# Four graph layers fused in one kernel: the bf16 parts of the normalised rows turned by DMA, the first MLP product moved into the weight tiles' PSUM banks, a new table of places

## The chip, the cores and the metric

One core of one Trainium2 chip. The time is device microseconds of one execution of the whole program (16 graphs, four layers each, one launch); what counts is the median of several runs.

## The reference, cut to what matters

16 graphs of 512 nodes with 128 features go through four layers. After each layer the input of the layer is added and the rows are normalised.

```python
x = _layernorm(x + _L0_gnn_ref(x, adj, ...))     # layer 0: attention over 8 heads, then an MLP
x = _layernorm(x + _L1_gnn_ref(x, adj, W, b, a)) # layer 1: graph attention, 4 heads
x = _layernorm(x + _L2_gnn_ref(x, adj, a0..a3))  # layer 2: (x*a) @ x.T by kind of edge, softmax, @ x
x = _layernorm(x + _L3_gnn_ref(x, adj, a_0..a_3))# layer 3: the same again
```

Layer 0, which the change concerns:

```python
normed = layer_norm(x, gamma1, beta1)
qkv = normed.reshape(b_, n_, H, HD).transpose(0, 2, 1, 3)          # H = 8, HD = 16
scores = jnp.einsum('bhqd,bhkd->bhqk', qkv, qkv) * scale
attn = jax.nn.softmax(jnp.where(mask, scores, -jnp.inf), axis=-1)
x = x + jnp.einsum('bhqk,bhkd->bhqd', attn, qkv)...                # heads side by side again
y = layer_norm(x, gamma2, beta2)
return x + jax.nn.gelu(y @ W1 + b1, approximate=False) @ W2 + b2   # W1: 128 x 512, W2: 512 x 128
```

## The kernel before, in words

The work of one graph ("batch" in the code) is a long chain of steps, and several batches are on the chip at once: a batch starts 14 places after the one before it (`START`). Every step has a place, a number relative to its batch's start, in one of the tables at the top of the file (`SCORES`, `WEIGHTS`, `X_PE`, `WHEN_SP`, ...). `course()` sorts all places, and each engine walks through them and issues its own steps in that order. The places therefore fix nothing but the order of the instructions on each engine's queue; when a step runs is decided by semaphores. A step that waits holds up everything behind it on its engine.

The steps that matter here, with the names in the rows below (engines: PE is TensorE, DVE VectorE, ACT ScalarE, POOL GpSimd, SP SyncE, which issues all DMAs):

- *Rows of layer 0.* DVE and POOL normalise `xin` into `qn`; POOL (`q_part`) splits it into three bf16 parts h, m, l in `QP`. PE turns each part, four products of 128x128 against the identity into bank X (`turn_part`, L1107), ACT copies it out of PSUM into `qTh`, `qTm`, `qTl` (`evacuate`, L689), and SP stores it in DRAM (`keep_part`, L397). Twelve DMAs (`stack`, L407) read the parts back as the stacked operands `stL` and `stR` of the head scores.
- *Scores of heads, unit A* (L1030): 32 bf16 products of 128x512 into the three S banks; DVE takes each tile's row maxima (L820). When four heads are done, POOL splits the maxima in three (`split`), PE turns them (`m0`, `m1`, L1113), ACT copies them to `mT`, and SP writes them as three rows of `stR` (`max_rows`, L424).
- *Weights of heads* (L1046, L1047): scores less maxima in one product and the turned mask in a second, into the two T banks; ACT takes the exponential out of T (L669). The mask is turned by DMA (`turn_mask`, L414). `OA` is the product with the values (L1067), `OT` its copy, and `oa0`, `oa1` are the turns of its halves into X (L1099).
- *MLP.* DVE and POOL normalise (`combine_a`, `ln2`), ACT writes `yn`, PE turns it into X (`yT`). Four products of 128x512 with `w1s` (`ff`, L1119) go into X one after another; ACT adds the bias on the way out (L715), and one Gelu runs over all 2048 columns (`gelu`, L693). `ff2` (L1126) multiplies by `w2s`. Meanwhile POOL's `add_up` makes the residual sum, and with it `xin` of that batch comes free for the load of a later one (`load_x`, L391).
- *Layers 1 to 3, units B, C, D:* scores into S, DVE (L830, L838) and ACT (L658) make exponentials in `Y`, PE turns them into the T banks (L1052), ACT copies them out (L671), and PE multiplies with the values into `OR` (L1077 for B, L1089 for C and D).

Bank X is one PSUM bank: each of its 19 uses in a batch waits until the one before it was read. S is a ring of three banks, T one of two: a tile is written when the tile two before it has been read by ACT (`weights`).

The instructions that load an activation table on ACT stand in the program where the function changes: before the Gelu, and before the exponential that follows it.

## Time and profile before

| | us |
|---|---|
| median of 3 runs | 1421.71 (1420.12 to 1422.26) |
| the profiled execution: its own time | 1422.09 |
| its span, from the first to the last instruction | 1420.2 |
| PE busy | 1287.5 (91%) |
| ACT busy | 1104.0 (78%) |
| DVE busy | 1031.7 (73%) |
| POOL busy | 615.5 (43%) |
| granted PE clock, share of full speed | 0.983 |

Busy is the time in which at least one instruction of an engine was in flight. Matmuls overlap, so the cost of one in a row of them is the distance from its start to the next start, and not its own duration. An engine's idle time is put down to whatever released the instruction that ended it.

### The profile page before, as it was taken

What the parts mean: (1) busy time and instruction counts of PE and PEld (TensorE: products, weight loads), DVE (VectorE), ACT (ScalarE), POOL (GpSimd) and SP (SyncE); (2) the same over time, 40 slices, a digit from 0 to 9 for tenths busy, and PEclk for the clock granted to TensorE, in tenths of its full rate; (3) what the DMA queues carried; (4) which work ended last, traced back from release to release, by engine and by line L of the source; (5) the groups of instructions that cost most, each with busy time, mean ns of one, the idle gap of its engine ahead of it and who ended that gap; (6) DMA issues with size and microseconds to landing.
All of it is one profiled execution on the core that took longest, in us unless ns stands there. A gap on an engine that the chain in (4) does not pass through costs nothing. (4 is left out here: it accounts for less than half of the span.)

```text
span 1420.2 us, 28084 instructions
## 1 busy us (share of the span) xinstructions
PE 1287.5 (91%) x9166; PEld 729.3 (51%) x9166; DVE 1031.7 (73%) x2977; ACT 1104.0 (78%) x2321; POOL 615.5 (43%) x858
## 2 busy tenths in 40 slices
PE   0787989999999999999999999999999999988764
PEld 0223345555555565555546565555546555646552
DVE  5655758787877969787777969787878869474742
ACT  1256787979797988979797978979797978877742
POOL 5244344263726455362726355362736333342221
PEclk9999999999999999999999999999999999999997
DMA  6634241413242431423232422324142410100000
GB/s 118 123 95 112 49 76 52 83 54 65 78 76 76 71 85 38 80 65 69 64 76 76 79 76 50 68 65 89 50 69 80 68 47 2 41 14 9 9 16 9
DMA packets 119636, 89.57 MB, mean 63 GB/s; under 512 B 46016, under 2 KB 102976, under 8 KB 119488
## 3 DMA queue, kind: packets, MB, share of 16 engines
q1 hardware_dynamic: 119488, 87.73, 28.1%
q8 instruction: 76, 1.25, 0.4%
q14 instruction: 72, 0.59, 0.1%
HBM read 63.84 MB, written 14.68 MB: 55 GB/s over the span
## 5 line engine op out<-in xcount | busy, mean ns | idle before, releaser
L820 DVE CUSTOM_DVE_ANT_0 spill<-S,bias 128x512 bf16<-128x512 f32 x512 | 336.1, 684 | 143.5 <-PE S L1030 143.4
L669 ACT ACTIVATE PT<-T 128x512 f32<-128x512 f32 x512 | 297.0, 601 | 120.9 <-PE T L1047 118.5
L830 DVE CUSTOM_DVE_ANT_0 Y<-S,bias 128x512 f32<-128x512 f32 x384 | 256.5, 688 | 155.0 <-PE S L1030 154.4
L658 ACT ACTIVATE Y<-Y 128x512 f32<-128x512 f32 x384 | 281.9, 741 | 34.5 <-DVE Y L838 34.4
L1052 PE MATMUL T<-identf,Y 128*128 128x128 f32 x1536 | 235.8, 282 | 24.9 <-ACT Y L658 13.2
L671 ACT ACTIVATE PT<-T 128x512 f32<-128x512 f32 x384 | 228.1, 615 | 36.2 <-PE T L1052 33.7
L1052 PEld LDWEIGHTS T<-identf,Y 128*128 128x128 f32 x1536 | 174.1, 143 | 142.5 <-ACT PT L671 85.6
L838 DVE SCALAR_TENSOR_TENSOR Y<-Y 128x2052 f32<-128x2052 f32 x96 | 221.1, 2303 | 1.5
L1030 PE MATMUL S<-stR,stL 96*128 96x512 bf16 x512 | 184.4, 393 | 22.5 <-DMA stR<-query_parts 19.9
L1046 PE MATMUL T<-stR,stL 99*128 99x512 bf16 x512 | 198.2, 387 | 5.8 <-ACT PT L671 1.9
L1047 PE MATMUL T<-mask,identh 128*128 128x512 bf16 x512 | 196.9, 385 | 0.0
L1089 PEld LDWEIGHTS OR<-x,PT 128*128 128x128 f32 x1024 | 134.8, 196 | 12.6 <-ACT PT L671 1.2
L1067 PE MATMUL OA<-PT,VA 128*32 128x512 f32 x1024 | 136.4, 605 | 3.9 <-ACT PT L669 3.6
L1089 PE MATMUL OR<-x,PT 128*128 128x128 f32 x1024 | 137.5, 279 | 0.0
L1030 PE MATMUL S<-xT,xaT 128*128 128x512 f32 x256 | 128.8, 620 | 3.5 <-ACT xT L689 3.2
L554 POOL CAST MP<-mxA 128x16 bf16<-128x16 f32 x32 | 6.3, 196 | 252.4 <-DVE mxA L820 252.4
L1046 PEld LDWEIGHTS T<-stR,stL 99*128 99x128 bf16 x512 | 50.2, 98 | 109.1 <-ACT PT L669 46.8
L1030 PEld LDWEIGHTS S<-stR,stL 96*128 96x128 bf16 x512 | 49.2, 99 | 98.3 <-DVE mxA L820 38.8
L1030 PE MATMUL S<-st1R,st1L 96*128 96x512 bf16 x256 | 91.7, 384 | 5.5 <-DMA st1R<-lpl 2.9
L326 POOL TENSOR_SCALAR xo<-OC,ln_out_mv,ln_out_rs 128x128 f32<-128x128 f32 x64 | 90.9, 1430 | 3.1 <-POOL ln_out_rs L312 3.0
L658 ACT ACTIVATION_READ_ACCUMULATOR Y<-Y 128x1 f32 x384 | 83.6, 218 | 0.0
L1030 PEld LDWEIGHTS S<-xT,xaT 128*128 128x128 f32 x256 | 44.9, 194 | 56.9 <-issue 30.6
(136 smaller groups left out, 1921.4 us busy)
## 6 DMA issues: line engine op xcount, KB each, us to landing
adji<-in_adj SPq DMA_DIRECT2D x16, 1024.0 KB, 5.8
adjj<-in_adj SPq DMA_DIRECT2D x16, 1024.0 KB, 5.9
stL<-query_parts SPq DMA_DIRECT2D x96, 128.0 KB, 4.5
stR<-query_parts SPq DMA_DIRECT2D x96, 128.0 KB, 6.8
xin<-in_x SPq DMA_DIRECT2D x16, 256.0 KB, 3.6
layer_result<-x SPq DMA_DIRECT2D x16, 256.0 KB, 2.5
out<-xo SPq DMA_DIRECT2D x16, 256.0 KB, 5.8
query_parts<-qTh SPq DMA_DIRECT2D x16, 128.0 KB, 1.7
```

Source lines behind the costliest of these rows:

```text
L658: act.activation(y, y, ACT.Exp, bias=Y[n % 2][:, i, N:N + 1], scale=-1.0, accum_out=total).then_inc(s_exp, 1)
L669: act.activation(dst, src, ACT.Exp, scale=D0 ** -0.5).then_inc(s_weighed, 1)
L671: act.activation(dst, src, ACT.Copy).then_inc(s_weighed, 1)
L820: dve.tensor_tensor_reduce(out=spill[:, n % NT, :], in0=src, in1=bias0[b % 2][:, i, :], scale=1.0, scalar=-3e38, op0=ALU.add, op1=ALU.max, ...
L830: dve.tensor_tensor_reduce(out=Y[r % 2][:, i, 0:N], in0=src, in1=bias1[b % 2][:, rows, :], scale=-1.0, scalar=3e38, op0=ALU.add, op1=ALU.m ...
L838: dve.scalar_tensor_tensor(out=Y[p][:, :, :], in0=Y[p][:, :, :], scalar=0.2, in1=Y[p][:, :, :], op0=ALU.mult, op1=ALU.min).then_inc(s_leak, 1)
L1030: pe.matmul(S[n % RING_S][:, :], lhsT, rhs, start=True, stop=True).then_inc(s_score, 1)
L1046: pe.matmul(dst[:, :], stL[b % 2][:, h, P * j:P * (j + 1)], stR[b % 2][:, h, :], start=True, stop=False)
L1047: pe.matmul(dst[:, :], identh[:, :], mask0[b % 2][:, j, :], start=False, stop=True).then_inc(s_weigh, 1)
L1052: ins = pe.transpose(dst[:, P * j:P * (j + 1)], Y[r % 2][:, i, P * j:P * (j + 1)], identf[:, :])
L1067: ins = pe.matmul(OA[W0 * h:W0 * (h + 1), :], VA[b % 3][:, j, GROUP * g + h, :], PT[n % 2][:, h, :], start=(j == 0), stop=(j == NT - 1))
L1089: ins = pe.matmul(OR[:, D * i:D * (i + 1)], PT[n % 2][:, i, P * j:P * (j + 1)], (x2 if kind == "C" else x3)[:, j, :], start=(j == 0), stop ...
```

## The change

Four things are edited:

1. `turn_part` on PE and the three copies on ACT go. SP issues four DMA transposes instead, one per 128 nodes, from `QP` straight into one tile `qT` that holds the three parts side by side (`turn_parts`). They wait until POOL has written the last part, and until the store of the batch before has read `qT`.
2. The three stores of a part become one of all three (`keep_parts`), which waits for the four turns.
3. The four products with `w1s` become a unit "F" of the weight stream: they are written into the two T banks, in turn with the other weight tiles, and ACT takes the Gelu with the bias straight out of PSUM, 512 columns at a time (`weigh`). `ff`, `gelu` and their places go. `ff2` waits for the last of the four. The table load stays in front of the first Gelu, and the next one in front of the exponential that follows.
4. All places are new, so the order of steps differs on every engine.

The tables are cut to two lines here, the rest of the diff is whole where it changes a step:

```diff
 WEIGHTS = {
...
+    ("F", 0): (25.26953125, 25.580078125, 25.708984375, 25.724609375),
 }
 WHEN_SP = {
-    "load_x": -16.8125, "load_adj": -15.5625, "keep0": -8.875, "keep1": -3.375, "keep2": -3.3125, "stack": -2.4375,
-    "mask": -5.5, "mrow0": 6.9375, "mrow1": 12.1875, "load_adj1": 18.875, "lstack": 32.9375, "save": 41.5,
-    "store": 68.9375,
+    "load_x": -15.375, "load_adj": -12.9375, "turn": -10.375, "keep": -4.25, "stack": -0.875, "mask": 1.0625,
+    "mrow0": 5.375, "mrow1": 14.375, "load_adj1": 19.8125, "lstack": 29.8125, "save": 55.9375, "store": 58.875,
 }
...
-        qT = {s: sb(f"qT{s}", [P, N], bf16) for s in "hml"}
+        qT = sb("qT", [P, 3, N], bf16)
...
-            def keep_part(k, b):
-                sp.wait_ge(s_xfree, turned("q" + "hml"[k], b))
+            def turn_parts(b):
+
+                sp.wait_ge(q_v.sem, q_v.upto(b, 7))
+                if b:
+                    sp.wait_ge(s_part, 16 * b)
+                for t in range(NT):
+                    sp.dma_start_transpose(qT[:, :, P * t:P * (t + 1)],
+                                           QP[:, t, :, :].rearrange("p k d -> p (k d)")).then_inc(s_qturn, 16)
+
+            def keep_parts(b):
+                sp.wait_ge(s_qturn, 16 * NT * (b + 1))
                 if b >= 2:
                     sp.wait_ge(s_stack, 16 * STACK_LOADS * (b - 1))
-                sp.dma_start(parts_dram[b % 2, k, :, :], qT["hml"[k]][:, :]).then_inc(s_part, 16)
+                sp.dma_start(parts_dram[b % 2].rearrange("s p n -> p s n"), qT[:, :, :]).then_inc(s_part, 16)
 
             def stack(b):
-                sp.wait_ge(s_part, 16 * 3 * (b + 1))
+                sp.wait_ge(s_part, 16 * (b + 1))
...
                     if b:
-                        pool.wait_ge(s_x, turned("ql", b - 1))
+                        pool.wait_ge(s_qturn, 16 * NT * b)
...
             def weigh(kind, k, b, i):
 
-                n, tile = UNIT_RANK[(kind, k), b], T_RANK[((kind, k), i), b]
+                tile = T_RANK[((kind, k), i), b]
+                if kind == "F":
+                    if i == 0:
+                        act.wait_ge(s_cv, 4)
+                        if b:
+                            act.wait_ge(s_x, turned("w2", b - 1))
+                    act.wait_ge(s_weigh, tile + 1)
+                    act.activation(hpre[:, i, :], T[tile % RING_T][:, :], ACT.Gelu, bias=b1c[:, i:i + 1]).then_inc(s_weighed, 1)
+                    return
...
-            def gelu(b):
-                act.wait_ge(s_xfree, turned("f3", b))
-                act.activation(hpre[:, :, :], hpre[:, :, :], ACT.Gelu).then_inc(gelu_v.sem, 1)
-
...
-                        act.activation(hpre[:, c, :], X[:, :], ACT.Identity, bias=b1c[:, c:c + 1]).then_inc(s_xfree, 1)
...
-                for s in "hml":
-                    if (b := on(at, X_ACT["q" + s])) is not None:
-                        if b:
-                            act.wait_ge(s_part, 16 * 3 * b)
-                        evacuate("q" + s, b, qT[s][:, :], Xh)
...
             def weights(kind, k, b, i):
...
+                if kind == "F":
+                    if i == 0:
+                        pe.wait_ge(s_cv, 4)
+                        pe.wait_ge(s_xfree, turned("yT", b))
+                    pe.matmul(dst[:, :], w1s[:, P * i:P * (i + 1)], yT[:, :], start=True, stop=True).then_inc(s_weigh, 1)
                     return
...
-            def turn_part(b, k):
-                pe.wait_ge(q_v.sem, q_v.upto(b, 2 * k + 3))
-                if n := X_RANK["q" + "hml"[k], b]:
-                    pe.wait_ge(s_xfree, n)
-                for t in range(NT):
-                    ins = pe.transpose(Xh[:, P * t:P * (t + 1)], QP[:, t, k, :], identh[:, :])
-                ins.then_inc(s_x, 1)
-
...
             def ff2(b):
                 pe.wait_ge(s_xfree, X_RANK["w2", b])
-                pe.wait_ge(gelu_v.sem, gelu_v.upto(b, 1))
+                pe.wait_ge(s_weighed, weighted("F", 0, b))
```

The places move instructions on every engine. The first place is PE in a steady batch, from the turn of `yn` on, with the MLP's first product (`w1s`). T<-identf,Y are turns of exponentials, S<-stR head scores, S<-st1R scores of layer 1, OR<-PT,VB its values. Before:

```order
L1099 MATMUL X<-identf,yn 128x128 x4
L1052 MATMUL T<-identf,Y 128x128 x4
L1030 MATMUL S<-stR,stL 128x512
L1030 MATMUL S<-st1R,st1L 128x512
L1119 MATMUL X<-yT,w1s 128x512
L1030 MATMUL S<-st1R,st1L 128x512
L1030 MATMUL S<-stR,stL 128x512
L1030 MATMUL S<-st1R,st1L 128x512
L1077 MATMUL OR<-PT,VB 32x128 x16
L1030 MATMUL S<-stR,stL 128x512
L1030 MATMUL S<-st1R,st1L 128x512
L1030 MATMUL S<-stR,stL 128x512
```

The other three products with `w1s` follow further on, and `w2` comes 42 rows after the turn of `yn`. The same place with the change:

```order
L1124 MATMUL X<-identf,yn 128x128 x4
L1077 MATMUL T<-identf,Y 128x128 x4
L1048 MATMUL S<-stR,stL 128x512
L1048 MATMUL S<-st1R,st1L 128x512
L1072 MATMUL T<-yT,w1s 128x512
L1048 MATMUL S<-st1R,st1L 128x512
L1072 MATMUL T<-yT,w1s 128x512
L1102 MATMUL OR<-PT,VB 32x128 x16
L1072 MATMUL T<-yT,w1s 128x512 x2
L1048 MATMUL S<-xT,xaT 128x512
L1077 MATMUL T<-identf,Y 128x128 x4
L1138 MATMUL X<-w2s,hpre 128x128 x16
```

`w2` now comes 11 rows after the turn of `yn`. Two rows further on, behind one more turn of Y, comes the first head score of the batch after the next.

The second place is SP's queue in a steady batch (what a row waits for stands behind it). Before, from the first store of a part to the stack's loads:

```order
L397 DMA query_parts<-qTh 128x512 [waits s_stack,s_xfree]
L424 DMA stR<-mT 1x16x128 [waits s_weigh,s_xfree]
L424 DMA stR<-mT 1x16x128 x2
L414 DMA_TRANSPOSE mask<-bias 128x4x128 [waits s_weigh,b0_done]
L414 DMA_TRANSPOSE mask<-bias 128x4x128 x3
L397 DMA query_parts<-qTm 128x512 [waits s_stack,s_xfree]
L397 DMA query_parts<-qTl 128x512 [waits s_stack,s_xfree]
L391 DMA xin<-in_x 128x4x128 [waits sum_v]
L407 DMA stL<-query_parts 16x8x512 [waits s_weigh,s_score,s_part]
L407 DMA stL<-query_parts 16x8x512 x5
L407 DMA stR<-query_parts 16x8x512 x6
```

The same with the change:

```order
L468 DMA out<-xo 128x4x128 [waits ln_out_done]
L416 DMA_TRANSPOSE qT<-QP 128x3x128 [waits s_part,q_v]
L416 DMA_TRANSPOSE qT<-QP 128x3x128 x3
L450 DMA stR<-mT 1x16x128 [waits s_weigh,s_xfree]
L450 DMA stR<-mT 1x16x128 x2
L403 DMA adjj<-in_adj 128x4x512 [waits b1_done]
L423 DMA query_parts<-qT 128x3x512 [waits s_stack,s_qturn]
L408 DMA xin<-in_x 128x4x128 [waits sum_v]
L433 DMA stL<-query_parts 16x8x512 [waits s_weigh,s_score,s_part]
L433 DMA stL<-query_parts 16x8x512 x5
L433 DMA stR<-query_parts 16x8x512 x6
```

The turns of `qT` stand ahead of the first maxima rows (`stR<-mT`) and behind the store of a finished batch (`out`); the mask's turns have moved behind the stack. At the start of the program the mask's turns stood between the stores of the first and the second part; now the parts' turns stand there, and the mask's come after the constants.

## Rows read from the trace of the kernel before

**Rows 1.** Windows, 2nd to 12th batch's `w2`: us; busy PE, PEld, DVE, ACT, POOL; clock; DMA; GB/s.
```profile
272.60:1064.80 792.20, 780.87 (x5722) 448.43 (x5721) 632.40 (x1851) 683.90 (x1451) 390.45 (x531) 1.00 0.31 70
```
**Rows 2.** Timeline, PE: start, us, what; `w2` of two batches, six batches apart.
```profile
272.59 3.73 PE L1126 MATMUL X<-w2s,hpre 128*128 128x128 f32 x32
...
747.90 3.73 PE L1126 MATMUL X<-w2s,hpre 128*128 128x128 f32 x32
```
**Rows 3.** Waits of PE in the stretch of rows 1: us in total, times, longest.
```profile
PE X L1099 <- ACT yn L320: 4.9, 10, 0.5
PE T L1052 <- ACT PT L671: 3.6, 10, 0.4
```
**Rows 4.** Groups of instructions, whole run: busy us, mean ns | idle before, releaser.
```profile
L1107 PE MATMUL X<-identh,QP 128*128 128x128 bf16 x192 | 20.1, 232 | 20.1 <-POOL QP L521 17.7 <-POOL QP L545 2.4
L689 ACT ACTIVATE qTh<-X 128x512 bf16<-128x512 bf16 x16 | 9.6, 600 | 38.8 <-PE X L1107 38.8
L715 ACT ACTIVATE hpre<-X,b1c 128x512 f32<-128x512 f32 x64 | 48.1, 752 | 4.4 <-PE X L1119 4.3
L693 ACT ACTIVATE hpre<-hpre 128x2048 f32<-128x2048 f32 x16 | 30.6, 1911 | 0.2
L693 ACT ACT_TABLE_LOAD x16 | 20.5, 1283 | 0.3
L658 ACT ACTIVATE Y<-Y 128x512 f32<-128x512 f32 x384 | 281.9, 741 | 34.5 <-DVE Y L838 34.4
```
**Rows 5.** Timeline, PE, two pieces of a steady batch.
```profile
702.83 1.07 PE L1067 MATMUL OA<-PT,VA 128*32 128x512 f32 x8
703.82 0.66 PE L1052 MATMUL T<-identf,Y 128*128 128x128 f32 x4
704.31 0.39 PE L1107 MATMUL X<-identh,QP 128*128 128x128 bf16 x4
704.54 0.38 PE L1030 MATMUL S<-st1R,st1L 96*128 96x512 bf16 x1
704.76 0.38 PE L1046 MATMUL T<-stR,stL 99*128 99x512 bf16 x1
...
739.14 1.03 PE L1119 MATMUL X<-yT,w1s 128*128 128x512 f32 x2
740.01 0.38 PE L1046 MATMUL T<-stR,stL 99*128 99x512 bf16 x1
```
**Rows 6.** The start: timeline, POOL and SP; DMA issues (KB, us to landing); a group.
```profile
17.05 0.61 POOL L545 CAST QP<-qn 128x512 bf16<-128x512 f32 x1
...
15.62 5.24 SPq L414 DMA_TRANSPOSE mask<-bias  x4
...
23.42 2.70 SPq L407 DMA_DIRECT2D stL<-query_parts  x6
...
query_parts<-qTl SPq DMA_DIRECT2D x16, 128.0 KB, 1.8
...
mask<-bias SPq DMA_TRANSPOSE x64, 2.5
...
L820 DVE CUSTOM_DVE_ANT_0 spill<-S,bias 128x512 bf16<-128x512 f32 x512 | 336.1, 684 | 143.5 <-PE S L1030 143.4
```
**Rows 7.** Timeline, PE, POOL, SP, a steady batch; the loads' landing; all `query_parts` DMAs.
```profile
713.44 0.60 PE L1099 MATMUL X<-identf,OT 128*128 128x128 f32 x4
...
746.59 0.38 PE L1030 MATMUL S<-stR,stL 96*128 96x512 bf16 x1
...
722.47 1.28 POOL L582 TENSOR_TENSOR sumx<-sumx,xin 128x512 f32<-128x512 f32 x1
...
724.27 3.03 SPq L407 DMA_DIRECT2D stL<-query_parts  x6
...
stR<-query_parts SPq DMA_DIRECT2D x96, 128.0 KB, 6.8
...
DMA to landing us min/median/max: 1.7/5.0/9.6
```

More of the change, by code:

```diff
@@ L45 @@
 SCORES = {
[9 rows of a table removed]
+    ("A", 0): (-0.66015625, 0.9453125, 0.982421875, 1.876953125),
+    ("A", 1): (-0.396484375, 2.83203125, 5.05859375, 5.107421875),
+    ("A", 2): (-0.01953125, 1.767578125, 1.783203125, 4.814453125),
+    ("A", 3): (0.166015625, 0.380859375, 3.373046875, 5.201171875),
+    ("A", 4): (0.306640625, 4.087890625, 9.900390625, 9.96484375),
+    ("A", 5): (-0.021484375, 0.033203125, 3.375, 9.822265625),
+    ("A", 6): (4.212890625, 8.396484375, 8.8125, 9.513671875),
+    ("A", 7): (7.7265625, 8.158203125, 9.572265625, 10.86328125),
@@ new lines @@
+    ("A", 1): (9.154296875, 9.560546875, 9.681640625, 9.822265625),
+    ("A", 2): (13.955078125, 14.03515625, 14.29296875, 14.37109375),
+    ("A", 3): (14.90625, 14.9609375, 15.875, 16.05859375),
+    ("A", 4): (16.896484375, 17.3828125, 17.3984375, 18.345703125),
+    ("A", 5): (18.580078125, 18.595703125, 18.83984375, 18.88671875),
+    ("A", 6): (19.171875, 19.1875, 19.267578125, 19.283203125),
+    ("A", 7): (19.8671875, 20.103515625, 20.443359375, 21.787109375),
+    ("B", 0): (36.14453125, 36.20703125, 36.380859375, 36.51953125),
@@ L273, in adj_resnorm_kernel @@
         cA_v, cA_r, x1_v = steps("cA_v", 1), steps("cA_r", 2), steps("x1_v", 1)
-        gelu_v, sum_v, lp_v = steps("gelu_v", 1), steps("sum_v", 2), steps("lp_v", 5)
+        sum_v, lp_v = steps("sum_v", 2), steps("lp_v", 5)
         cB_v, cB_r = steps("cB_v", 1), steps("cB_r", 1)
@@ L478, in _ @@
                         max_rows(b, g)
-                for k in range(3):
-                    if (b := on(at, WHEN_SP[f"keep{k}"])) is not None:
-                        keep_part(k, b)
+                if (b := on(at, WHEN_SP["turn"])) is not None:
+                    turn_parts(b)
+                if (b := on(at, WHEN_SP["keep"])) is not None:
+                    keep_parts(b)
                 if (b := on(at, WHEN_SP["stack"])) is not None:
@@ L661, in weigh @@
             def weigh(kind, k, b, i):
-                n, tile = UNIT_RANK[(kind, k), b], T_RANK[((kind, k), i), b]
+                tile = T_RANK[((kind, k), i), b]
[7 more added lines that the diff above has]
+                    return
+                n = UNIT_RANK[(kind, k), b]
                 if i == 0 and n >= 2:
@@ L708, in _ @@
                     evacuate("yT", b, yT[:, :], X[:, :])
-                for c in range(FC):
-                    if (b := on(at, X_ACT[f"f{c}"])) is not None:
-                        act.wait_ge(s_cv, 4)
-                        if c == 0 and b:
-                            act.wait_ge(s_x, turned("w2", b - 1))
-                        act.wait_ge(s_x, turned(f"f{c}", b))
-                        act.activation(hpre[:, c, :], X[:, :], ACT.Identity, bias=b1c[:, c:c + 1]).then_inc(s_xfree, 1)
-                if (b := on(at, WHEN_ACT["gelu"])) is not None:
-                    gelu(b)
                 if (b := on(at, X_ACT["x1T"])) is not None:
@@ L1154, in _ @@
                     turn("yT", b, yn)
-                for c in range(FC):
-                    if (b := on(at, X_PE[f"f{c}"])) is not None:
-                        ff(b, c)
                 if (b := on(at, X_PE["w2"])) is not None:
@@ L1172, in _ @@
                     turn("xT3", b, x3)
-                for k in range(3):
-                    if (b := on(at, X_PE["q" + "hml"[k]])) is not None:
-                        turn_part(b, k)
                 if at == FOLD:
```

59 lines of the change are left out of this document (36 added, 23 removed), and 30 rows, old and new, of tables (EXPS, HEAD_VALUES, SCORES, WEIGHTS).

## The prediction

> **What bounds the kernel now.** I read the windows first. In the 792 us between the second and the twelfth batch's `w2` product TensorE is busy 780.9 us, DVE 632, ScalarE 684, GpSimd 390 [rows 1]: a reader should see one full engine and three with 14% or more to spare. Batches pass at TensorE's pace: `w2` starts at 272.59 and, six batches later, at 747.90, so one batch takes 79.2 us [rows 2]. Time is therefore gained by work that TensorE no longer does, or by waits of TensorE that go; a microsecond saved on ScalarE counts only where TensorE was waiting for it. Of waits little is on record: 11.3 us of idle in those ten batches (the window less its busy time [rows 1]), of which 4.9 before the turn of `yn` and 3.6 before the turns of the weights `Y` [rows 3].
>
> **The turns of the three parts leave TensorE.** The profile lists 192 products of 128x128 with 20.1 us busy [rows 4], but matmuls overlap in that account. The stride tells the cost: the four of one part start at 704.31 and the next product starts at 704.54 [rows 5], 0.23 us for a group. There are 3 x 16 = 48 groups. The six of the first two batches stand where TensorE waits anyway; 42 x 0.23 = **9.7 us** come off the path. ScalarE loses three copies a batch, 9.6 us for 16 of one kind [rows 4], 28.7 us in all, and the Gelu over 2048 columns, 30.6 us [rows 4], while the four bias copies (0.752 us each) become four Gelus of the same size. I price a Gelu like the copy that it replaces; 59 us less on ScalarE is worth nothing by itself, since ScalarE had 108 us to spare in those ten batches [rows 1].
>
> **The first MLP product moves from bank X into the two T banks.** It adds no product. What it changes is who waits. The third product writes the bank of the first, so it waits for the first Gelu. Behind the first product TensorE now has a score, the second product and a `VB` value group: 0.22 + 0.87 + 1.0 = 2.1 us by the strides of [rows 5] (the value group is priced like the `OA` group, 0.99). ScalarE needs a table load, 1.283, and a Gelu, 0.752: 2.04 us [rows 4], if it is there in time; one exponential, 0.741 and the read of its sum, stands ahead of the load. So the new wait lies between 0 and about 0.95 us a batch; I take 0.25, nearer to none because TensorE spends another 0.9 us between the turn of `yn` and the first product. Before, the table load, the long Gelu and the next load stopped the T copies too, and that is where the 0.36 us wait for `PT` comes from [rows 3]. Old waits of 0.85 us a batch against new ones of 0.25 and some 0.3 for the `Y` tiles behind the Gelus: 0.3 a batch less, 14 batches, **4 us**. Its ends: all 11.3 us of the stretch and as much in proportion for 14 batches gone (16 us gained), or 0.7 a batch added (10 us lost).
>
> **SP's queue.** Three stores of a part become one, and four DMA turns come in. Four turns of `mask` took 5.24 us of SP at the start [rows 6]; `qT` is three quarters of that in columns, so 3.9 to 5.24; I take 5.24. In a steady batch they stand behind `out` and ahead of the maxima rows `stR<-mT`, of `keep`, of the next `xin` and of the twelve `stack` loads. The scores of a batch need the stack, and the new places put the first of them right behind the `w2` of the batch two earlier. Two lengths race there, both counted from the turn of the second half of heads (`OT`), at 713.44 [rows 7]. The loads: that turn is followed by `add_up`, which ends at 723.75, `xin` waits for it, the first stack load goes out at 724.27, the second six take as long as the first, so the last starts about 729.8, and lands 6.8 later [rows 7]: 23.1 us after the turn. TensorE, by the new order: three turns into X and five into T at 0.49, eight pairs of mask products at 0.44, 14 bf16 scores at 0.22, two `OA` and two `VB` groups at 1.0, four MLP products and a full-precision score at 0.87 [rows 5], and `w2` at 3.57, its 3.73 [rows 2] less the overlap of 0.16 that the others show: 3.9 + 3.5 + 3.1 + 4.0 + 4.4 + 3.6 = 22.5 us, plus the waits on the way, 0.5 before `yn` [rows 3] and 0.25 at the Gelu: 23.2. Before, that score came at 746.59 [rows 7], 33 us after the turn. So 10 us of cover shrink to none; I price the wait at 0, and keep the other end for a rival.
>
> A row and a rule stand against each other here. The row: on TensorE a group of four turns took 0.23 us, while a DMA turn takes 1.3 us of SP, a quarter of those 5.24, and lands 2.5 us after its issue [rows 6]. By the row the exchange pays only where nobody waits for the landing. The Trainium skill, *VectorE: DVE Perf Modes*, "Rules for kernel authors", says to turn 128x128 on TensorE if the result may go to PSUM, and its section "The three transpose paths" gives 390 ns there and 1309 ns by DMA; were 192 turns all on the path, its figures would make the kernel 176 us slower (an estimate from that page).
>
> **The start.** The last part of batch 0 is ready at 17.66, and the stack went out at 23.42 [rows 6]. Now: four turns issued by 22.9, the last landed by about 24.1, one store of 384 KB (2.5 us, between the 1.8 of a third of it and three times that), `xin`: 27.0, so 3.6 us later. Then 22 scores instead of 16 precede the first maxima, six more at 0.68 on DVE [rows 6]: 4.1. The first weights so come 7.7 us later. Ten scores instead of 16 and eight weight tiles instead of twelve then stand before the second maxima: most of it comes back. I take **1.5 us** lost; ends 0 and 7.7. The drain keeps its chain; 0, with 5 us either way.
>
> **The sum.** The profiled execution took 1422.1 us (span 1420.2, 1.9 around it), 0.4 above the median of 1421.7. 1422.1 - 9.7 - 4 + 1.5 = 1409.9: I forecast **1410 us**, 1400 to 1418 as this case's own range.
>
> **The rivals.**
> - *Late stack, slower.* If the stack's landing loses the race of [rows 7], TensorE stands still once in each batch, behind `w2`. It decides from the point where the chain is longer than the 23.2 us that TensorE needs. Landings of up to 9.6 us are on record [rows 7]: a chain 2.8 longer costs 14 x 2.8 = 39 us; half of it costs 20. 1410 + 20 = **1430**, up to 1449. For it: GpSimd runs `add_up` behind other batches' steps, and SP now carries 4 us more. Against: [rows 3] names no load among TensorE's waits, and by the working above the two lengths are level.
> - *Nothing is gained.* The DMA turn is what batch 0 waits for, and its 7.7 us at the start are never made up, while old waits are only exchanged for new ones: 1422.1 - 9.7 + 7.7 = **1420**. That is the skill's rule at work in the one place where the turn is surely on the path; its other turns are covered, as far as [rows 7] can tell. For it: after the start TensorE has no slack to catch up in.
> - *More is gained.* All idle of the full stretch goes, 16 us in place of 4, and the start costs nothing: 1422.1 - 9.7 - 16 = **1396**; with 5 to 8 us from a better fill and drain, 1388. For it: ScalarE is 59 us lighter and no part waits for bank X.
> - That the change doesn't do what it says is ruled out by the order: no `QP` product is left on TensorE, and the four MLP products write T.
>
> **How the numbers follow.** Forecast 0.45, more gained 0.20, nothing gained 0.12, late stack 0.23. A measurement of this kernel tells 0.2%, 2.8 us, from no change. Forecast and more gained lie below 1419: faster 0.65; same 0.12; slower 0.23. The range runs from 1388 to 1434: it takes in the two middle cases whole, leaves out the far ends of the best (0.07) and of the late stack (0.12).
>
> **What would show it.** Right: no `QP` products; a period of 78 to 78.6 us between `w2` starts; ScalarE busy near 1045 us; TensorE's idle before the MLP's third product under 0.3 us. The race: idle before S of the `stR` scores released by a landing of `query_parts`, once a batch, would show the slower rival; none, and a period under 77.5, the better one. Wrong altogether would be a bound elsewhere: maxima rows landing late behind the DMA turns, seen as TensorE waiting before the first mask products of a batch, or a period above 80 us.

## The result, and the profile after

The changed kernel takes 1371.43 us (median of 4 runs, 1366.47 to 1377.98), the kernel before 1421.89 us in the same comparison: a ratio of 0.965, 95% interval 0.9602 to 0.9698. The forecast was 1410 us in a range from 1388 to 1434: the sign was right, the gain was four times the forecast's, and the time lies below the range.

The page's busy times and its granted clock in 40 slices, for the changed kernel (span 1376.1 us, the longest of its four runs; its own time is 1377.98):

```profile
PE 1245.9 (91%) x8871; PEld 724.0 (53%) x8974; DVE 1040.2 (76%) x2977; ACT 1064.0 (77%) x2257; POOL 603.3 (44%) x858
...
PEclk9999999999999999999999999999999999999986
```

In the stretch below the granted clock of TensorE is full, the 1.00 in the row, as it is in [rows 1]. Ahead of it and behind it the clock drops for short stretches from 2.4 to 1.2 GHz in both kernels: from 120 to 190 us, where TensorE is busy for 59 of the 70 us here and for 62 before, its mean is 0.93 here and 0.96 before, and at the end the last two slices show it. Next the same windows as [rows 1] and the timeline rows of `w2` six batches apart, which answer to [rows 2]. Batches are counted from 0, as in the code, so the stretch runs from batch 2's `w2`, the third in time, to batch 12's:

```profile
261.60:1019.00 757.40, 751.33 (x5533) 447.20 (x5602) 637.76 (x1850) 660.92 (x1411) 381.38 (x531) 1.00 0.38 78
```

```profile
261.56 3.74 PE L1138 MATMUL X<-w2s,hpre 128*128 128x128 f32 x32
...
715.60 3.74 PE L1138 MATMUL X<-w2s,hpre 128*128 128x128 f32 x32
```

Ten batches take 757.4 us where they took 792.2: 75.7 us a batch in place of 79.2, 34.8 us in these ten. What start and end give can't be read from `w2`, since the new order moves it forward within its batch: it stands 7.8 us behind the turn of `yn`, before 21.2. That turn serves as the mark instead, here that of batch 2, first before, then with the change:

```profile
251.38 0.66 PE L1099 MATMUL X<-identf,yn 128*128 128x128 f32 x4 [0.49 <-ACT yn L320]
...
253.78 0.65 PE L1124 MATMUL X<-identf,yn 128*128 128x128 f32 x4
```

So the start loses 2.4 us. From batch 12's turn of `yn` (1043.6 before, 1011.2 now) to the end of the span it is 376.6 us before and 364.9 now: the end, with three more batches in it, gains 11.7. Together 34.8 - 2.4 + 11.7 = 44.1, the difference of the two spans. (The medians lie 50.5 apart; the profiled run of the changed kernel is the slowest of its four.) TensorE is still the one full engine; ScalarE has 23 us less to do in the ten batches, VectorE 5 more.

What TensorE waits for in that stretch, by the list of waits, is one line where [rows 3] had two others:

```profile
PE S L1048 <- DMA stR<-query_parts: 0.7, 2, 0.5
```

The waits for `yn` and `PT` are gone: 8.5 us of recorded idle in ten batches. But 34.8 us were gained, and the turns' own length is 7 of them. **The rest does not stand in the list of waits of either kernel.** It stands under TensorE's busy time, and the timeline shows it. Two pieces of the kernel before, on PE (start, length, what, idle before it with its releaser):

```profile
567.38 0.38 PE L1030 MATMUL S<-stR,stL 96*128 96x512 bf16 x1
568.25 0.66 PE L1099 MATMUL X<-identf,yn 128*128 128x128 f32 x4 [0.49 <-ACT yn L320]
...
576.06 0.38 PE L1046 MATMUL T<-stR,stL 99*128 99x512 bf16 x1
576.28 0.38 PE L1047 MATMUL T<-mask,identh 128*128 128x512 bf16 x1
577.02 0.66 PE L1052 MATMUL T<-identf,Y 128*128 128x128 f32 x4 [0.36 <-ACT PT L671]
```

A score of 512 columns is on record with 0.38 us, but the next product can start 0.22 us after it, as 576.06 and 576.28 show. So a stall of up to 0.16 us behind a bf16 product leaves no idle at all, and a longer one is told 0.16 short: the turn of `yn` starts 0.87 us after the score, 0.65 late, and its row says 0.49. I took the stride from every product to the next over seven steady batches and subtracted the usual stride of its kind (0.22 bf16, 0.43 for half a full-precision product, 0.11 for a turn). What is left over is 4.6 us a batch before and 2.1 now, about half of the latter being switches between kinds of product that both kernels have. That is 2.5 us a batch, 0.7 more are the turns themselves, and 0.3 of the 3.5 hang on how finely the usual strides are taken (with 0.218, 0.429 and 0.109 it is 5.7 and 2.9, and nothing is left over).

Where did they stand? Three places of the kernel before hold 1.4 us a batch: 0.65 us before the turn of `yn`, and 0.25 and 0.52 before two turns of `Y` that start at 575.35 and 577.02 in the batch above. The others are many and short, 0.1 to 0.3 us each. Those two turns wait for copies out of T, and these stand behind `look`, ScalarE's check of the adjacency, and not behind the Gelu, whose table load comes 8 us later. ScalarE before:

```profile
572.66 2.05 ACT L698 ACTIVATE junk<-adji,minus 128x2048 bf16<-128x2048 int32 x1
...
576.31 0.66 ACT L671 ACTIVATE PT<-T 128x512 f32<-128x512 f32 x1
...
584.92 1.28 ACT L693 ACT_TABLE_LOAD   x1
```

From that load to the end of the next one, at 590.9, no product of TensorE is more than 0.1 us late: in the old order the long Gelu stops TensorE hardly at all.

The MLP's stretch with the change, from the turn of `yn` up to the fourth product with `w1s`, on TensorE:

```profile
632.19 0.66 PE L1124 MATMUL X<-identf,yn 128*128 128x128 f32 x4
632.69 0.60 PE L1077 MATMUL T<-identf,Y 128*128 128x128 f32 x4
633.12 0.38 PE L1048 MATMUL S<-stR,stL 96*128 96x512 bf16 x1
633.34 0.38 PE L1048 MATMUL S<-st1R,st1L 96*128 96x512 bf16 x1
633.63 1.10 PE L1072 MATMUL T<-yT,w1s 128*128 128x512 f32 x2
634.56 0.38 PE L1048 MATMUL S<-st1R,st1L 96*128 96x512 bf16 x1
634.78 1.02 PE L1072 MATMUL T<-yT,w1s 128*128 128x512 f32 x2
635.73 1.08 PE L1102 MATMUL OR<-PT,VB 128*32 128x128 f32 x32
636.86 1.98 PE L1072 MATMUL T<-yT,w1s 128*128 128x512 f32 x4
```

and ScalarE beside it:

```profile
634.83 1.28 ACT L697 ACT_TABLE_LOAD   x1 [0.16 <-PE T L1072]
636.12 1.26 ACT L697 ACTIVATE hpre<-T,b1c 128x512 f32<-128x512 f32 x2
638.02 0.69 ACT L697 ACTIVATE hpre<-T,b1c 128x512 f32<-128x512 f32 x1 [0.64 <-PE T L1072]
638.88 0.69 ACT L697 ACTIVATE hpre<-T,b1c 128x512 f32<-128x512 f32 x1 [0.17 <-PE T L1072]
639.59 1.28 ACT L685 ACT_TABLE_LOAD   x1
640.88 0.73 ACT L685 ACTIVATE Y<-Y 128x512 f32<-128x512 f32 x1
```

The third product starts 1.13 us after the start of the value group, 0.12 more than the 1.01 after which products follow the other groups of this kind: the wait for the first Gelu that the forecast put at 0.25 is there and small. From the first table load to the next exponential ScalarE needs 6.05 us; it waits 0.81 us for TensorE in that stretch, TensorE 0.12 for it.

### The profile page after: what moved, and what is told of

Its sections match the earlier page's. It is cut to its first block and busy times, and to the rows that moved or that the text cites. A ratio compares the mean times of both kernels' runs of the same rounds, so it can differ in the third digit from the quotient of the medians.

```text
span 1376.1 us, 27364 instructions
## 1 busy us (share of the span) xinstructions
PE 1245.9 (91%) x8871; PEld 724.0 (53%) x8974; DVE 1040.2 (76%) x2977; ACT 1064.0 (77%) x2257; POOL 603.3 (44%) x858
## 5 line engine op out<-in xcount | busy, mean ns | idle before, releaser
L705 ACT ACTIVATE PT<-T 128x512 f32<-128x512 f32 x512 | 286.8, 595 | 74.0 <-PE T L1066 39.3
L685 ACT ACTIVATE Y<-Y 128x512 f32<-128x512 f32 x384 | 274.6, 717 | 13.4 <-DVE Y L856 13.2
L707 ACT ACTIVATE PT<-T 128x512 f32<-128x512 f32 x384 | 217.3, 591 | 55.3 <-PE T L1077 54.1
L1048 PE MATMUL S<-stR,stL 96*128 96x512 bf16 x512 | 194.6, 399 | 59.4 <-DMA stR<-query_parts 53.0
L1077 PEld LDWEIGHTS T<-identf,Y 128*128 128x128 f32 x1536 | 179.9, 142 | 112.2 <-issue 46.8
L1066 PE MATMUL T<-mask,identh 128*128 128x512 bf16 x409 | 156.9, 384 | 0.0
L1114 PEld LDWEIGHTS OR<-x,PT 128*128 128x128 f32 x1024 | 127.5, 196 | 10.2 <-ACT PT L707 2.3
L1114 PE MATMUL OR<-x,PT 128*128 128x128 f32 x1024 | 130.3, 279 | 1.1 <-ACT PT L707 1.1
L1048 PE MATMUL S<-xT,xaT 128*128 128x512 f32 x256 | 123.5, 606 | 1.8 <-ACT xT L725 1.7
L325 POOL TENSOR_SCALAR ln_x_ve<-ln_x_mv 128x4 f32<-128x4 f32 x32 | 20.6, 645 | 204.1 <-DVE ln_x_mv L318 204.1
L685 ACT ACTIVATION_READ_ACCUMULATOR Y<-Y 128x1 f32 x384 | 74.7, 195 | 0.0
L1102 PE MATMUL OR<-PT,VB 128*32 128x128 f32 x2048 | 70.0, 278 | 2.7 <-ACT PT L707 2.6
```

Of the source, the lines that this page charges most:

```text
L685: act.activation(y, y, ACT.Exp, bias=Y[n % 2][:, i, N:N + 1], scale=-1.0, accum_out=total).then_inc(s_exp, 1)
L705: act.activation(dst, src, ACT.Exp, scale=D0 ** -0.5).then_inc(s_weighed, 1)
L707: act.activation(dst, src, ACT.Copy).then_inc(s_weighed, 1)
L1048: pe.matmul(S[n % RING_S][:, :], lhsT, rhs, start=True, stop=True).then_inc(s_score, 1)
L1066: pe.matmul(dst[:, :], identh[:, :], mask0[b % 2][:, j, :], start=False, stop=True).then_inc(s_weigh, 1)
L1077: ins = pe.transpose(dst[:, P * j:P * (j + 1)], Y[r % 2][:, i, P * j:P * (j + 1)], identf[:, :])
```

## The experiments

All eighteen runs, with the period (a tenth of the time from batch 2's to batch 12's `w2`) and the first `w2`, both read off the timeline of PE. "Old" and "new" are the tables of places. The first `w2` compares kernels whose MLP stands at like places only, since `w2` itself moves within its batch.

| run | places | parts turned by | MLP's first product | period, us | first `w2`, us | median, us | ratio to before |
|---|---|---|---|---|---|---|---|
| before | old | TensorE | X | 79.2 | 126.3 | 1421.9 | 1 |
| changed | new | DMA | T | 75.7 | 123.9 | 1371.4 | 0.965 (0.9602 to 0.9698) |
| old_places_q | old | DMA | X | 78.8 | 140.8 | 1433.8 | 1.0094 (1.0068 to 1.0119) |
| old_places_f | old | TensorE | T | 93.8 | 128.1 | 1630.6 | 1.1465 |
| old_places_both | old | DMA | T | 92.4 | 138.9 | 1633.5 | 1.1496 |
| old_places_f_block | old | TensorE | T, in a block | 86.4 | 126.9 | 1528.5 | 1.0781 |
| old_places_both_block | old | DMA | T, in a block | 86.1 | 141.6 | 1535.7 | 1.0833 |
| old_places_f_own_block | old | TensorE | T, new places | 85.8 | 124.8 | 1517.8 | 1.0681 |
| before_four_places | old, four moved | TensorE | X | 79.4 | 131.8 | 1433.2 | 1.0076 (1.0057 to 1.0095) |
| new_places_f | new | TensorE | T | 77.7 | 117.0 | 1389.8 | 0.9781 (0.9759 to 0.9803) |
| new_places_f_turns_moved | new | TensorE | T | 77.2 | 114.9 | 1385.0 | 0.9744 (0.9716 to 0.9771) |
| new_places_q | new | DMA | X | 88.5 | 133.2 | 1559.3 | 1.0986 |
| new_places_none | new | TensorE | X | 90.2 | 123.7 | 1566.4 | 1.1038 |
| new_places_q_old_tail | new, MLP old | DMA | X | 95.2 | 136.1 | 1668.0 | 1.1757 |
| after_scalar_load | new | DMA | T | 78.0 | 123.5 | 1404.0 | 0.9874 (0.9859 to 0.9889) |
| after_long_only | new | DMA | T | 77.5 | 124.4 | 1397.7 | 0.9841 (0.9811 to 0.9871) |
| after_load_in_idle | new | DMA | T | 75.7 | 124.7 | 1381.8 | 0.9734 (0.9709 to 0.9759) |
| changed_again | new | DMA | T | 75.7 | 123.7 | 1373.0 | 0.9656 (0.9628 to 0.9683) |
| first_part_by_tensor | new | DMA, batch 0 TensorE | T | 75.7 | 116.7 | 1368.7 | 0.9627 (0.9609 to 0.9645) |
| first_part_by_tensor_again | new | DMA, batch 0 TensorE | T | 75.8 | 118.4 | 1368.5 | 0.9615 (0.9589 to 0.9641) |

Two theories stood at the outset. P: the gain is the new order's. C: it is the code's, by ScalarE's relief. A third, B, came up on the way: the unit in T and the new order only fit each other.

### The code changes in the old order

The code of the change with the tables of before; the new steps take the places of the old ones.

```diff
 WHEN_SP = {
-    "keep0": -8.875, "keep1": -3.375, "keep2": -3.3125,
+    "turn": -6.703125, "keep": -3.375,
 WEIGHTS = {
+    ("F", 0): (25.25, 26.359375, 27, 27.234375),
```

> Places of the kernel before, the parts turned by DMA, the MLP as before. Both theories: the 42 groups of turns on the path at 0.23 us come off and nothing else, 1412 us, a period of 78.5 us. If the copies that ScalarE loses with the turns were what mattered: under 1400 us.

> Places of the kernel before, the parts turned by TensorE and copied by ScalarE as before, the MLP's first product in the T banks with four Gelus of 512 columns. Theory P: 1418 to 1422 us, a period of 79 us. Theory C: 1385 to 1400 us, a period of 76.7 to 77.7 us.

> Both code changes (the parts turned by DMA; the MLP's first product in the T banks with four Gelus), but the places of the kernel before. Theory P (the gain is the new order's: it takes away short waits of TensorE that its busy time hides, and the code changes only take the turns off): about 1422 - 10 = 1412 us, a period of 78.5 us. Theory C (the gain is the code's: ScalarE's long Gelu no longer holds up the copies of T, whatever the order): 1375 to 1390 us, a period of 76 to 76.8 us.

The DMA turns alone take 0.45 us off the period, of the 0.7 us that were expected. But the first `w2` is 14.5 us later, and the whole is 0.94% slower. Part of that is SP's queue at the old places: the parts' turns are issued from 17.84 to 23.04, and the mask's turns then stand ahead of the store of the parts, so that the stack goes out at 31.42 us where it went out at 23.42 [rows 6]. The MLP's unit alone is a disaster that neither theory had, and one group of ScalarE's rows tells why:

```profile
L671 ACT ACT_TABLE_LOAD x62 | 79.5, 1283 | 15.9 <-PE T L1051 15.0
...
L659 ACT ACT_TABLE_LOAD x46 | 59.0, 1283 | 0.9
L679 ACT ACT_TABLE_LOAD x16 | 20.5, 1283 | 0.3
```

Each bias copy ran with the exponentials' table; each Gelu needs its own. At the old places of the four copies, exponentials stand between them: 124 loads where both kernels have 32, and 92 x 1.283 us is 7.4 us of ScalarE's time a batch, where the period grew by 14.6. TensorE's clock has a share in that too: its mean over the ten batches is 0.93 here, where both kernels have 1.00, which by estimate is up to 6.6 us a batch (0.07 of 93.8, reached if TensorE was never idle in the slow stretches). The Trainium skill, *ScalarE: Activation LUTs*, "Rules for kernel authors", says to group functions by table set and to finish one set before switching; the rows agree.

So the four must stand in a block. Two trials, the second at the places that the change itself uses:

```diff
-    ("F", 0): (25.25, 26.359375, 27, 27.234375),
+    ("F", 0): (26.703125, 26.8125, 26.90625, 27.046875),
```

> As the kernel with old places and the four Gelus, but the four products and their Gelus stand as one block between two exponentials of unit B3, so that ScalarE loads tables twice a batch (32 of them in all, not 124); w2 stays at its old place. Theory P (the gain is the order's): 1412 to 1422 us, a period of 78.7 to 79.2 us. Theory C (the gain is the unit's, given a block): 1385 to 1400 us, a period of 76.7 to 77.7 us.

> The same with the parts turned by DMA too. From the run with only the DMA turns in the old places (a period 0.4 us shorter, a start 14 us longer): 6 to 11 us above whatever the kernel with the block alone takes, and a period 0.4 us shorter than its.

```diff
+    ("F", 0): (25.26953125, 25.580078125, 25.708984375, 25.724609375),
```

> Places of the kernel before; the MLP's first product in the T banks with its four Gelus at the places that the change gives them (25.27 to 25.72), a stretch in which the old order has neither an exponential nor a weight of layer 0, so two table loads a batch; w2 and all else as before. The two earlier trials of the unit in the old order loaded tables 7.8 and 3.9 times a batch (124 and 62 of them) and took 15% and 8% longer. Theory P (the rest of the gain is the order's): 1405 to 1422 us, a period of 78.4 to 79.2 us. Theory C (it is the unit's): 1380 to 1395 us, a period of 76.5 to 77.5 us. Theory B (neither alone; the unit and the order only fit each other): above 1425 us, a period over 79.5 us.

The first block had a weight of layer 0 in it, which is an exponential too: 62 loads, 86.4 us. With the DMA turns too it takes 7 us more and 0.3 us a batch less, as expected. The second has 32 loads and is hardly better. TensorE's waits there, over seven batches:

```profile
PE T L1056 <- ACT Y L659: 16.4, 7, 2.3
PE T L1056 <- ACT PT L681: 14.7, 7, 2.5
```

Right behind the block the old order has turns of `Y` on TensorE; their exponentials stand behind the block on ScalarE, and TensorE stands still twice a batch, 2.3 and 2.1 us. And at these waits its clock falls, in every one of the ten batches. Of the two rows of turns of `Y` below, the second starts behind the first wait; eight products took 1.09 us ahead of it and 1.94 behind it. Under them is the window of the slow stretch, with the clock, 0.50, as its third number from the end:

```profile
595.95 1.09 PE L1056 MATMUL T<-identf,Y 128*128 128x128 f32 x8
...
607.88 1.94 PE L1056 MATMUL T<-identf,Y 128*128 128x128 f32 x8 [2.35 <-ACT Y L659]
```

```profile
607.60:617.80 10.20, 7.85 (x53) 5.35 (x54) 3.06 (x5) 9.24 (x21) 0.84 (x4) 0.50 0.01 3
```

The mean clock of the ten batches is 0.96, by the same estimate up to 3.4 us a batch (0.04 of 85.8). Theory C falls for the old order: the unit with its right number of table loads loses 6.5 us a batch there, and theory B has what it asked for, a period over 79.5. How much of the 6.5 is the waits' and how much the clock's was not separated.

### The new order without the code

```diff
-    ("F", 0): (25.26953125, 25.580078125, 25.708984375, 25.724609375),
 X_PE = {
+    "f0": 25.26953125, "f1": 25.765625, "f2": 26.265625, "f3": 26.609375, "w2": 27.5625,
 WHEN_ACT = {
+    "gelu": 26.90625,
```

> The new places and the DMA turns, but the MLP's first product in bank X with four bias copies and one Gelu over 2048 columns; the five places of products and Gelu spread by hand over 1.6 units, w2 half a unit later. Theory P: 1375 to 1388 us, a period of 76 to 76.8 us. Theory C: 1400 to 1412 us, a period of 77.8 to 78.8 us.

> The new places with neither code change (both put back, their places by hand). Theory P: 1390 to 1402 us, a period of 77.8 to 78.5 us. Theory C: 1412 to 1425 us, a period of 79 us or more, like the kernel before.

In a third run the MLP and what follows it have the places of the kernel before again:

```diff
-    "f0": 25.26953125, "f1": 25.765625, "f2": 26.265625, "f3": 26.609375, "w2": 27.5625,
+    "f0": 25.25, "f1": 26.359375, "f2": 27, "f3": 27.234375, "w2": 28.814453125,
```

> The new places and the DMA turns, with the MLP in bank X and its places, w2, lnf and the projection at those of the kernel before, where that order had room for them (the earlier trial pressed them into the new, shorter stretch: 88.5 us a batch). Theory P (the order brings the gain, with either MLP): 76 to 77.5 us a period, 1378 to 1395 us. Theory B (the order's gain needs the unit in T and the early w2): 79 us or more, 1425 us or more.

Theory P falls too: 88 to 95 us a batch. With bank X, its four copies and a long Gelu, `w2` can't come as early as the new order has it; the largest waits on record are for copies out of T (27.2 us in eight batches of new_places_q); those for the bias copies out of bank X are 7.8. The clock falls here too, to a mean of 0.96, 0.96 and 0.92 over the ten batches. The places of the old steps were chosen by hand in these runs, and a better choice may cost less; that the order by itself brings the gain is not shown by any run, and not ruled out for places fitted to the old MLP.

A small repair of the old order, for the waits that the strides show. The four places are those of the turn of `yn`, its copy, the first product with `w1s` and the check of the adjacency (`look`); only the moved places of each line are printed:

```diff
-    "yT": 24.876953125, "f0": 25.25,
+    "yT": 25.21875, "f0": 25.5,
...
-    "yT": 25,
+    "yT": 25.234375,
...
 WHEN_ACT = {
-    "look": -1.994140625,
+    "look": -10.453125,
```

> The kernel before with four places moved and no code changed: the turn of yn and the first w1s product on TensorE three products later, the copy of yT with it, and ScalarE's 2.3 us check of the adjacency (junk) into the stretch where ScalarE idles 3.7 us a batch. Theory P: short waits of TensorE that sit under its busy time go by order alone; by strides the turn of yn waits 0.65 us, the turns behind the check 0.52 + 0.25 us: a period of 77.8 to 78.6 us, 1400 to 1413 us. Theory C: 79 us and 1420 us, since ScalarE stays as full as it was.

The wait for `yn` went, and another grew. Over seven batches the list now has:

```profile
PE T L1052 <- ACT PT L671: 10.1, 14, 1.0
```

that is 1.4 us a batch, and the period is 79.4, where 77.8 to 78.6 was expected by theory P. The first `w2` is 5.5 us later. Moving these places exchanged one wait for ScalarE for another.

### ScalarE's lost work, put back

Now the changed kernel, with work put back on ScalarE that nobody reads, of the kind and length that the change took off: a Gelu over 2048 columns into the scratch tile behind the four, and three copies of 512 columns. The waits that guard the scratch tiles are cut here.

```diff
                     act.activation(hpre[:, i, :], T[tile % RING_T][:, :], ACT.Gelu, bias=b1c[:, i:i + 1]).then_inc(s_weighed, 1)
+                    if i == FC - 1:
...
+                        act.activation(junk[:, :, :], hpre[:, :, :], ACT.Gelu).then_inc(s_spare, 1)
...
+                for s in "hml":
+                    if (on(at, COPY[s]) or 0) > 1:
...
+                        act.activation(spare2[:, :], w1s[:, :], ACT.Copy).then_inc(s_spare2, 1)
```

> The changed kernel with the work put back on ScalarE that it lost, and nothing else: a Gelu over 2048 columns behind the four (into the scratch tile, 1.9 us) and three copies of 512 columns (0.6 us each) where the turned parts were copied, 3.7 us a batch, of which nobody reads anything. Theory C (the gain is ScalarE's relief): 1400 to 1415 us, a period of 77.5 us or more. Theory P (ScalarE has 10 us a batch to spare in the new order): at most 1380 us, a period under 76.2 us.

The second run of this group has the long Gelu and not the copies. The third has the same amount, a copy over 2048 columns for the Gelu, at other places:

```diff
-COPY = {"h": -11.3125, "m": -10.515625, "l": -8.515625}
+LONG = 31.6328125
+COPY = (-9.5, -9.4921875, -9.484375)
```

> The changed kernel with only the spare Gelu over 2048 columns behind the four (1.9 us a batch), without the three copies. Both additions together cost 2.3 us a batch. Theory H (what counts is how long ScalarE holds up the copies and exponentials at one spot): most of it, a period of 77.3 to 77.9 us, 1393 to 1402 us. Theory L (ScalarE's load as a whole counts): about half, a period of 76.6 to 77 us.

> The same 3.7 us a batch of spare work, put where ScalarE idles for 2.0 and 2.1 us in the changed kernel's order: a copy over 2048 columns behind the copy of the first heads, three copies of 512 ahead of the projection's. Theory H: nothing, a period of 75.6 to 76 us, 1368 to 1377 us. Theory L: 77.5 us or more, like the run with the load at the places of the kernel before.

The load behind the Gelus and where the parts' copies stood costs 2.2 us a batch, the long Gelu alone 1.8 of them. The rows of the run with the long Gelu alone, first ScalarE, then TensorE, then TensorE's waits over seven batches:

```profile
571.42 0.69 ACT L698 ACTIVATE hpre<-T,b1c 128x512 f32<-128x512 f32 x1 [0.17 <-PE T L1081]
572.14 1.91 ACT L704 ACTIVATE junk<-hpre 128x2048 bf16<-128x2048 f32 x1
574.07 1.28 ACT L686 ACT_TABLE_LOAD   x1
575.36 0.72 ACT L686 ACTIVATE Y<-Y 128x512 f32<-128x512 f32 x1
```

```profile
577.04 1.88 PE L1057 MATMUL S<-xT,xaT 128*128 128x512 f32 x4
580.11 1.14 PE L1086 MATMUL T<-identf,Y 128*128 128x128 f32 x8 [1.19 <-ACT PT L714]
```

```profile
PE T L1086 <- ACT PT L714: 8.5, 7, 1.2
```

The exponentials behind the Gelu come 1.9 us later, and so do the copies out of `T`. In the new order the check of the adjacency (1.99 us from 576.79) stands between the two as well. TensorE has no free T bank to turn into until the copy is done: 1.2 us recorded at one place, 1.8 by strides. The same 3.7 us of work a batch in ScalarE's two idle stretches costs nothing in the period: 75.7 us a batch, and no wait for ScalarE on TensorE's list. So the amount of ScalarE's work alone does not decide, since it has ten spare microseconds a batch; what decides here is **how long it is held at one spot with TensorE's next products behind it**. (The median of that run, 1381.8, lies 9 to 10 us above the changed kernel's two, and the intervals of the ratios do not meet. Its profiled execution, the fastest of its four, has a span of 1374.7, the changed kernel's period and its end. Where its other executions lose time is not known.)

### The turns, in the new order

The new tables with the parts turned by TensorE and copied by ScalarE as before, at places chosen by hand; in the second run one turn stands 4 us later, behind a copy for which it had waited.

```diff
 X_PE = {
+    "qh": -11.40625, "qm": -10.609375, "ql": -8.609375,
...
-    "qm": -10.609375,
+    "qm": -9.84375,
```

> The new places with the MLP's first product in the T banks, but the three parts turned by TensorE and copied by ScalarE as before (their places chosen by hand: each turn about 5 to 15 us after its part is ready). Both theories: 48 groups at 0.23 us come back, 1371 + 11 = 1382 us, a period of 76.3 us; more than 1390 us would mean that the bank X or ScalarE's three copies cost more than their length.

> The new places and the four Gelus with the parts turned by TensorE, the second part's turn 4 us later than in the first trial, where it waited 0.69 us a batch for the copy of xT. What is left is the turns' own length, 3 x 0.23 us: a period of 76.3 to 76.9 us, 1375 to 1382 us; if ScalarE's three copies are what costs, it stays at 77.3 us or more.

Both lie above what was expected (76.3, then 76.3 to 76.9). The period is 77.2, so the turns and their copies cost 1.4 us a batch here, twice the turns' own 0.7. The three copies as spare work cost 0.4 (78.0 less 77.5). The remaining 0.3 was not followed up.

These runs split the 3.5 us a batch in two steps that were measured: **the new order together with the unit in T takes off 2.0 (79.2 to 77.2), the DMA turns in that order another 1.4 (77.2 to 75.7).** How the 2.0 divide between order and unit is open, since each without the other was slower. The long Gelu's 1.8 is no part of this sum: that is its price behind the four Gelus of the new order, while in the kernel before TensorE was at most 0.1 us late around it.

### The start

In the changed kernel batch 0 waits for the DMA turn. SP of the changed kernel, and below it SP of the kernel in which the three parts of batch 0 alone are turned by TensorE:

```profile
17.60 5.19 SPq L416 DMA_TRANSPOSE qT<-QP  x4
23.99 0.39 SPq L423 DMA_DIRECT2D query_parts<-qT  x1
24.43 0.48 SPq L408 DMA_DIRECT2D xin<-in_x  x1
26.86 2.70 SPq L433 DMA_DIRECT2D stL<-query_parts  x6
```

```profile
15.34 4.07 SPq L428 DMA_DIRECT2D query_parts<-qT  x3
19.45 0.43 SPq L412 DMA_DIRECT2D xin<-in_x  x1
20.85 2.70 SPq L443 DMA_DIRECT2D stL<-query_parts  x6
```

```diff
+                if b == 0:
+                    for k in range(3):
+                        sp.wait_ge(s_ffree, k + 1)
+                        sp.dma_start(parts_dram[0, k, :, :], qT[:, k, :]).then_inc(s_part, 16)
+                    return
...
+            def turn_first(k):
+                pe.wait_ge(q_v.sem, q_v.upto(0, 2 * k + 3))
+                if k:
+                    pe.wait_ge(s_ffree, k)
+                for t in range(NT):
+                    ins = pe.transpose(Xh[:, P * t:P * (t + 1)], QP[:, t, k, :], identh[:, :])
+                ins.then_inc(s_first, 1)
```

> The changed kernel, but the three parts of batch 0 alone are turned by TensorE and copied by ScalarE, with three stores, since the start waits for them; batches 1 to 15 by DMA. With the new places and the turns on TensorE throughout, the stack's loads went out at 20.64 us and w2 of batch 0 at 117.0, in the changed kernel at 26.86 and 123.9. If the DMA turn sets the start: w2 of batch 0 at 117 to 119, 1363 to 1368 us, 5 to 7 us below the changed kernel. If the start is made up later: 1369 to 1373 us.

> The changed kernel as it is, for a comparison on one chip with the next run: 1366 to 1378 us, w2 of batch 0 at 123 to 125 us, a period of 75.6 us.

> The three parts of batch 0 by TensorE, the rest by DMA, beside the changed kernel on the same chip. If the 7 us at the start are kept to the end: 5 to 9 us below the run beside it, w2 of batch 0 at 116 to 118. If they are made up later, or are within what the clock of start and end varies: within 3 us of it.

On one chip the two lie 4.4 us apart, where 5 to 9 were expected (1368.5 and 1373.0; the intervals of their ratios, 0.9589 to 0.9641 and 0.9628 to 0.9683, overlap a little), the first `w2` 5.3, the last `w2` 5.1, the spans 4.8 apart. What batch 0 loses is kept to the end. The mixed kernel, 0.9615 and 0.9627 of the time before in its two runs, has the lowest medians here.

## Why the prediction was wrong

**The turns: right in length, short in effect.** Three groups a batch at 0.23 us were reckoned; by strides the twelve recorded products of a batch held 0.67 us of the path. But in the old order only 0.45 came off, and in the new one 1.4: that their copies on ScalarE cost another 0.4 a batch at their spots, and that 0.3 more hang on them, was not in the sum.

**The third product's wait: right in kind, a little dear.** 0.25 us a batch was forecast, 0.12 is there.

**SP's race: right, and as close as told.** The timeline of one batch, SP and PE:

```profile
709.55 2.80 SPq L433 DMA_DIRECT2D stR<-query_parts  x6
...
719.17 0.60 PE L1077 MATMUL T<-identf,Y 128*128 128x128 f32 x4
719.61 0.38 PE L1048 MATMUL S<-stR,stL 96*128 96x512 bf16 x1
```

The sixth of these loads went out at 711.92 and landed, by its DMA's record, at 719.46; the score that needs it started at 719.61, the turns' usual stride after the row ahead of it. In ten batches TensorE waited for it twice, 0.7 us. The rival of the late stack did not come true, by 0.15 us in this batch.

**The start: right.** The stack went out 3.4 us later (26.86 against [rows 6]'s 23.42; forecast 3.6). The first weights of heads started at 63.63 us where they started at 54.67, 9.0 later (forecast 7.7), and by batch 2's turn of `yn` 2.4 us of loss were left (forecast 1.5, between 0 and 7.7). By the last experiment the DMA turn costs 5 us at the first `w2`, and these stay. The end, 0 in the forecast, gains what its three batches gain (3 x 3.5) and about 1 us more.

**What failed is the step "Of waits little is on record: 11.3 us of idle in those ten batches"**, and with it the bound of 16 us on what could be gained from them. That idle is the window less a busy time in which each product's end is modelled, 0.38 us where the next may start after 0.22. By strides there were 46 us of stalls and switches in those ten batches, some 35 of them stalls, and 25 of the 46 went. So 780.9 us of 792.2 looked like 1.4% to gain, and 3.5% (34.8 less the turns' 6.7, of 792.2) went in the same stretch beside the turns. The term that this made too small is "0.3 a batch less, 14 batches, 4 us": beside the turns' length 2.8 us a batch went. The Trainium skill, *Perfetto Trace Analysis*, "Identifying the Most-Contended Engine", says that the busy share of matmuls "is not a good measure of how close you are to roofline, because pipelined PE instructions look smaller in the trace". That the busy share misleads agrees with this trace; here it does so the other way, since a product of 0.38 us on record has a stride of 0.22.

**A reading was wrong beside it**: that the table load, the long Gelu and the next load are "where the 0.36 us wait for `PT` comes from". The copy that this wait waits for ended 8 us ahead of the table load and stood behind the check of the adjacency. So the forecast looked for the gain of item 4 of the change, the new places, at the MLP and in the two races of SP and the start, and gave nothing to what the new order does at the check, before `yn` and at the many short stalls.

**"59 us less on ScalarE is worth nothing by itself" held only by itself.** In the old order the relief brought nothing beyond the turns' own length: 78.8 us a batch without the copies, 85.8 with the unit in T and two table loads a batch. But spare time elsewhere in the batch, the forecast's reason, is the wrong measure. Put behind the four Gelus of the new order, a Gelu of 1.91 us costs 1.8 us a batch; 3.7 us in the idle stretches cost nothing in the period. ScalarE's busy time itself came out at 1064.0 us, where 1045 was the sign given; that was not followed up.

## What to carry to other kernels

Measure the slack of TensorE by the strides between starts, not by busy time or the list of waits: the first 0.16 us of each stall behind a bf16 product of 512 columns lay under its modelled end here. A long instruction on a helper engine had its price at its spot, so try it in an idle stretch before counting its load; and a code change and the order on in-order queues are to be tried together: the code in the old order, and the new order without the unit in T, were 1% to 18% slower here. Look at the granted clock of each trial, too: in the trials with periods of 85 us and more a part of the loss is TensorE's clock, which fell at the new standstills. Compare two orders by a step that both have at the same place: `w2` moved by 13 us within its batch, and by it the start seemed to gain 11 us where it lost 2.4. A slow path that is hidden in the steady state (the DMA turn) can be worth a second, fast path for the first pass, where it is not: 4.4 us here.

## What was not expected

- Four small Gelus in place of four bias copies and one long Gelu save 2.2 us of ScalarE a batch (0.69 each against 0.75 and 1.91) with the same number of table loads, but only as a block: spread over the old places they brought 124 table loads of 1.283 us where there had been 32, and the period grew by 14.6 us.
- With the order fitted to the code, TensorE's stalls and switches are 2.1 us in a batch of 75.7; the same MLP unit in the old order, with the turns on TensorE, had 11.4 in 85.8 (old_places_f_own_block), in which the longer strides at the lower clock are counted too.
- TensorE's clock, full through the ten batches of both kernels, fell once in each of these batches of that run, at two waits of about 2 us each, for 7 to 10 us.
- DMA turns of 128 rows by 384 columns of bf16 took 1.3 us of SP each, the same as the turns of 128x512 `mask` in [rows 6], so three quarters of the width saved next to nothing (5.19 and 5.24 us for four).
